# Every sixth ring load of a masked gram kernel begun on ScalarE's queue instead of SyncE's

## The chip, the cores and the metric

The kernel runs on one core of a Trainium2 chip. Its time is the device time of the whole program in microseconds; the time before is the median of three runs.

## The reference

For each of 2048 batch rows b, x[b] is a 40 x 128 matrix (fp32). The reference forms the gram matrix of its 40 rows, weights it with the part of W above the diagonal, and sums it to one number:

```python
mask = jnp.triu(jnp.ones((F, F)), k=1)
gram = jnp.einsum('bfd,bgd->bfg', x, x)
logit = jnp.einsum('bfg,fg->b', gram, W * mask)
return logit[:, None]
```

This is the sum over f, d of x[b, f, d] times (W * mask) x[b] at the same place, and that is how the kernel computes it: a matmul, a product by elements, a sum.

## The kernel before, in words

Three batch rows are stacked on the partitions (K = 3, 120 lanes), a *triple*; there are 682 triples and two batch rows over. `weights` holds W * mask three times on the diagonal of a 120 x 120 matrix. Triples are taken in *groups* of 16 (G): 42 groups (GROUPS) go through a ring, and the 10 triples left, with the two batch rows over, go through `x_end`.

A group passes these engines:

- **SyncE** loads it into one of six slots of `x_ring` (`load`, L114 to L119): 128 rows by 16 triples, each piece 512 B long. The load of group g >= 6 first waits until both products of group g - 6 are done (`multiplied`, L124), as these are the last to read the slot.
- **TensorE** multiplies it with `weights` in four matmuls of 512 columns into one of two halves of PSUM (`group`, L188; the matmul is L186). The profile shows each as two passes. It waits for the load (L203, L207) and, for each half group, for the product of two groups before (L192).
- **VectorE** multiplies the result by elements with the same slot into one of three `products` buffers (PRODS), in two instructions of 8 triples each (`multiply`, L241). Before the first it waits until ScalarE and VectorE have summed group g - 3 (L277, L278), which held the buffer.
- **ScalarE** sums 9 of the 16 triples along d, one instruction each, with the sum as a by-product (`group_sums` and `sums`, L302), and counts `act_summed` per group.
- **GpSimd** halves the other 7 (L165), and VectorE adds up the halves (`sum_halves`, L245) after it has multiplied the next group.

On TensorE, VectorE, GpSimd and ScalarE the first six groups are written out, and the other 36 run in a hardware loop of six groups a turn (ROUNDS = 6). SyncE's program is written out. At the end, matmuls with `batch_ones` add up the lanes of each batch row, and the logits are stored. At the start ScalarE's queue loads the three `w_blocks` pieces (L315), from which VectorE makes `weights`.

The order of the work is set by this program order on each engine and by the semaphores. The change touches SyncE's loop over the loads (L122 to L125) and ScalarE's loop over the groups (L318 to L323).

Of the kernel before, what the change touches and what calls it, by code (L numbers as in the profile page):

```python
# [5 lines left out]
def masked_gram_logit_kernel(nc: bass.Bass, x: bass.AP, w: bass.AP, out: bass.AP):  # L6
# [14 lines left out]
    LANES = K * F  # L21
# [3 lines left out]
    STEPS = 2  # L25
# [3 lines left out]
    RING = 6  # L29
    PRODS = 3  # L30
    FIRST = RING
    ROUNDS = (TRIPLES // G - FIRST) // RING
    GROUPS = FIRST + ROUNDS * RING
    END = TRIPLES - GROUPS * G
# [13 lines left out]
    ALL_LANES = 128  # L48
    TURN = 2 * G
    assert REST and ROUNDS > 1 and SHARED[-1] == len(ENDS) - 1 and FIRST % 2 == 0 and BULK == ROWS * PER  # L50


    x_triples = x[0:K * TRIPLES, :, :].rearrange("(t k) f d -> (k f) t d", k=K)
    x_rows = x.rearrange("b f d -> (b f) d")
# [3 lines left out]
    with ctx:  # L58
        def sb(name, shape):
            return ctx.enter_context(nc.sbuf_tensor(name, shape, fp32))  # L60

        def sem(name):
            return ctx.enter_context(nc.semaphore(name))
# [4 lines left out]
        x_ring = sb("x_ring", [ALL_LANES, RING, G, D])  # L68
# [24 lines left out]
        x_loaded = [sem(f"x_loaded_{s}") for s in range(RING)]  # L93
# [3 lines left out]
        multiplied = sem("multiplied")  # L97
# [11 lines left out]

        block = ctx.enter_context(nc.Block())  # L110

        @block.sync
        def _(sp):
            def load(slot, turn, odd):  # L114
                first_row = (turn * TURN + odd) * LANES
                rows = x_rows[first_row:first_row + TURN * LANES, :]
                sp.dma_start(x_ring[:, slot, :, :],
                             rows.rearrange("(g p) d -> p g d", p=2 * LANES)[0:ALL_LANES, :, :])\
                  .then_inc(x_loaded[slot], 16)  # L119


            for g in range(GROUPS):  # L122
                if g >= RING:
                    sp.wait_ge(multiplied, (g - RING + 1) * STEPS)  # L124
                load(g % RING, g // 2, g % 2)  # L125
            for i, (a, b) in enumerate(ENDS):
                b = min(b, END)
                sp.dma_start(x_end[:, a:b, :], x_triples[:, GROUPS * G + a:GROUPS * G + b, :])\
                  .then_inc(end_loaded[i], 16)

            sp.wait_ge(end_cleared, 1)
            sp.dma_start(x_end[0:REST * F, END, :], x_rest).then_inc(end_loaded[-1], 16)

            sp.wait_ge(logits_ready, 1)
            sp.dma_start(out[0:BULK * K, :].rearrange("(p n) o -> p (n o)", n=PER * K), logits[:, :])\
              .then_inc(stored, 16)

            sp.wait_ge(logits_ready, 2)
            sp.dma_start(out[BULK * K:TRIPLES * K, :].rearrange("(p n) o -> p (n o)", n=K),
                         end_logits[0:TRIPLES - BULK, :]).then_inc(stored, 16)  # L140
            sp.wait_ge(stored, 48)

        @block.gpsimd
        def _(pool):
# [18 lines left out]
            def halve(prods):  # L163

                return nc.gpsimd.tensor_tensor(prods[:, :, 0:D // 2], prods[:, :, 0:D // 2], prods[:, :, D // 2:D],  # L165
                                               ALU.add)

            for g in range(FIRST):
                pool.wait_ge(multiplied, (g + 1) * STEPS)
                halve(products[:, g % PRODS, ON_ACT:G, :]).then_inc(halved, 1)  # L170
            with pool.Fori(0, ROUNDS) as r:  # L171
                for i in range(RING):
                    g = FIRST + i
                    pool.wait_ge(multiplied, (r * RING + g + 1) * STEPS)  # L174
# [8 lines left out]
        def _(pe):  # L183
# [4 lines left out]
            def group(half, slot, multiplied_before):  # L188
                for a, b in HEADS:
                    if a % STEP == 0 and multiplied_before is not None:  # L190

                        pe.wait_ge(multiplied, multiplied_before + a // STEP + 1)  # L192
                    last = columns(y[:, half, a:b, :], x_ring[0:LANES, slot, a:b, :])
                    if b % STEP == 0:
                        last.then_inc(y_ready, 1)
# [5 lines left out]
            pe.wait_ge(weights_ready, 1)  # L201
            for g in range(FIRST):
                pe.wait_ge(x_loaded[g], 16)  # L203
                group(g % 2, g, (g - 2) * STEPS if g >= 2 else None)
            with pe.Fori(0, ROUNDS) as r:
                for i in range(RING):
# [29 lines left out]
        def _(dve):  # L236
# [7 lines left out]
            def sum_halves(prod, turn, odd):  # L244
                nc.vector.tensor_reduce(lane_sums[:, bass.ds(turn * TURN + odd + 2 * ON_ACT, G - ON_ACT, 2)],  # L245
                                        products[:, prod, ON_ACT:G, 0:D // 2], AX.X, ALU.add)\
                  .then_inc(dve_summed, 1)
# [16 lines left out]
            for g in range(FIRST):  # L264
# [5 lines left out]
                if g >= 1:  # L270

                    dve.wait_ge(halved, g)
                    sum_halves((g - 1) % PRODS, (g - 1) // 2, (g - 1) % 2)
            with dve.Fori(0, ROUNDS) as r:
                for i in range(RING):
# [21 lines left out]
        @block.scalar  # L297
        def _(act):
            def sums(prods, triples, first_sum, apart=1):

                for j in range(triples):
                    last = nc.scalar.activation(prods[:, j, :], prods[:, j, :], ACT.Copy,  # L302
                                                accum_out=lane_sums[:, bass.ds(first_sum + j * apart, 1)])
                return last

            def group_sums(prod, group, turn, odd):
                for k in range(-(-ON_ACT // STEP)):
                    a, b = k * STEP, min((k + 1) * STEP, ON_ACT)

                    act.wait_ge(multiplied, group * STEPS + k + 1)  # L310
                    last = sums(products[:, prod, a:b, :], b - a, turn * TURN + odd + 2 * a, apart=2)
                last.then_inc(act_summed, 1)

            for k in range(K):
                act.dma_start(w_blocks[k * F:(k + 1) * F, :].rearrange("g (c f) -> g c f", c=K),  # L315
                             w.rearrange("g (c f) -> g c f", c=1).broadcast_to([F, K, F])).then_inc(w_loaded, 16)

            for g in range(FIRST):  # L318
                group_sums(g % PRODS, g, g // 2, g % 2)
            with act.Fori(0, ROUNDS) as r:  # L320
                for i in range(RING):
                    g = FIRST + i
                    group_sums(g % PRODS, r * RING + g, r * (RING // 2) + g // 2, g % 2)  # L323
            for i, (a, b) in enumerate(ENDS):
                act.wait_ge(end_multiplied, i + 1)
                sums(end_products[:, a:b, :], END_ON_ACT[i], GROUPS * G + a).then_inc(end_act_summed, 1)
            act.wait_ge(logits_ready, 2)
            act.dma_start(out[TRIPLES * K:B, :].rearrange("(p n) o -> p (n o)", p=1),
                          end_logits[TRIPLES - BULK:SUMS - BULK, 0:REST]).then_inc(stored, 16)
# [19 lines left out]
```

## Time and profile before

| What | Value |
|---|---|
| Median of three runs | 171.63 us (170.95 to 171.69) |
| The profiled execution, its own time | 171.47 us |
| Its span, first to last instruction | 169.7 us |
| TensorE busy | 161.8 us, 95% |
| VectorE busy | 127.9 us, 75% |
| ScalarE busy | 118.3 us, 70% |
| DMA | 44.81 MB, mean 264 GB/s over the span |
| Mean granted TensorE clock | 0.992 of full |

The profile is one execution. Busy shares are averages over the whole span, so the start (until the first matmul at 8.3 us) and the tail are in them. Matmuls are pipelined and their ends modelled: a TensorE that is shown as busy may be waiting for data between the passes, and the distance from one group to the next says more than the share.

### The profile page before, as it was taken

What the parts mean: (1) busy time and instruction counts of PE and PEld (TensorE: products, weight loads), DVE (VectorE), ACT (ScalarE), POOL (GpSimd) and SP (SyncE); (2) the same over time, 40 slices, a digit from 0 to 9 for tenths busy, and PEclk for the clock granted to TensorE, in tenths of its full rate; (3) what the DMA queues carried; (4) which work ended last, traced back from release to release, by engine and by line L of the source; (5) the groups of instructions that cost most, each with busy time, mean ns of one, the idle gap of its engine ahead of it and who ended that gap; (6) DMA issues with size and microseconds to landing.
All of it is one profiled execution on the core that took longest, in us unless ns stands there. A gap on an engine that the chain in (4) does not pass through costs nothing.

```text
span 169.7 us, 2563 instructions
## 1 busy us (share of the span) xinstructions
PE 161.8 (95%) x376; PEld 67.7 (40%) x376; DVE 127.9 (75%) x136; ACT 118.3 (70%) x767; POOL 50.2 (30%) x55
## 2 busy tenths in 40 slices
PE   7399999999999999999999999999999999999774
PEld 7334444444434343433334333333333433333334
DVE  0015888887888788888788888788887888887682
ACT  3006788868887777776777776777766777867582
POOL 3002222432243222342222432223432223422230
PEclk9999999999999999999999999999999999999996
DMA  3999999999999999999999999999999999999300
GB/s 104 282 291 289 291 289 293 291 289 290 292 292 291 291 289 290 283 295 290 290 291 289 292 290 290 290 290 291 289 292 289 291 290 291 290 290 238 68 0 2
DMA packets 24062, 44.81 MB, mean 264 GB/s; under 512 B 1273, under 2 KB 2553, under 8 KB 24057
## 3 DMA queue, kind: packets, MB, share of 16 engines
q1 hardware_dynamic: 23665, 44.71, 96.5%
q10 hardware_dynamic: 392, 0.06, 0.2%
q14 instruction: 4, 0.03, 0.1%
q8 instruction: 1, 0.02, 0.0%
HBM read 44.75 MB, written 0.01 MB: 264 GB/s over the span
## 4 chain that ended last, share of the span: by engine, by line
issue 57%; POOL 22%; PE 13%; DMA 4%; DVE 1%; POOLq 1%; ACTq 1%; DVEq 0%
POOL products L165 22%; PE psum L186 12%; DMA w_blocks<-in_L_rec_W_dram 4%; PE psum L226 1%; DVE products L241 1%; POOLq L174 1%; ACTq L315 1%; DVE lane_sums L245 0%; POOLq L171 0%; DVE weights L263 0%; DVE logits L293 0%; DVE end_logits L295 0%; DVEq L262 0%
## 5 line engine op out<-in xcount | busy, mean ns | idle before, releaser
L186 PE MATMUL psum<-x_ring,weights 120*120 120x512 f32 x336 | 152.3, 609 | 3.5 <-DVE weights L263 2.6
L302 ACT ACTIVATE products<-products 120x128 f32<-120x128 f32 x378 | 111.2, 295 | 45.0 <-DVE products L241 45.0
L241 DVE TENSOR_TENSOR products<-psum,x_ring 120x1024 f32<-120x1024 f32 x84 | 102.9, 1225 | 30.9 <-PE psum L186 27.3
L186 PEld LDWEIGHTS psum<-x_ring,weights 120*120 120x120 f32 x336 | 59.8, 185 | 95.5 <-issue 63.7
L165 POOL TENSOR_TENSOR products<-products 120x448 f32<-120x448 f32 x42 | 47.8, 1137 | 114.0 <-DVE products L241 114.0
L302 ACT ACTIVATION_READ_ACCUMULATOR products<-products (+1 forms) x378 | 70.7, 187 | 0.0
L245 DVE TENSOR_REDUCE lane_sums<-products 120x448 f32 (+1 forms) x42 | 25.6, 609 | 0.1
L200 PE MATMUL psum<-zeros 120*120 120x128 f32 x20 | 4.6, 428 | 1.1 <-DVE zeros L260 1.1
L263 DVE TENSOR_TENSOR weights<-w_blocks,mask 120x120 f32<-120x120 f32 x1 | 0.3, 283 | 6.9 <-DMA w_blocks<-in_L_rec_W_dram 6.9
L200 PEld LDWEIGHTS psum<-zeros 120*120 120x120 f32 x20 | 4.3, 320 | 1.1 <-DVE zeros L260 1.1
L226 PE MATMUL psum<-batch_ones,lane_sums 120*112 120x3 f32 x12 | 2.5, 334 | 1.0 <-DVE lane_sums L245 1.0
L226 PEld LDWEIGHTS psum<-batch_ones,lane_sums 120*112 120x112 f32 x12 | 2.4, 287 | 1.6 <-issue 1.6
L302 ACT ACT_TABLE_LOAD x1 | 1.3, 1283 | 2.4 <-issue 2.4
L186 PE MATMUL psum<-x_end,weights 120*120 120x512 f32 (+1 forms) x6 | 2.5, 557 | 0.0
L302 ACT ACTIVATE end_products<-end_products 120x128 f32<-120x128 f32 x5 | 1.5, 304 | 0.7 <-DVE end_products L284 0.7
L284 DVE TENSOR_TENSOR end_products<-psum,x_end 120x512 f32<-120x512 f32 (+1 forms) x3 | 1.9, 637 | 0.0
L186 PEld LDWEIGHTS psum<-x_end,weights 120*120 120x120 f32 x6 | 1.1, 183 | 1.5 <-issue 1.5
L165 POOL TENSOR_TENSOR end_products<-end_products 120x128 f32<-120x128 f32 x2 | 0.9, 456 | 0.9 <-DVE end_products L284 0.9
L302 ACT ACTIVATION_READ_ACCUMULATOR end_products<-end_products 120x1 f32 x5 | 0.9, 187 | 0.0
L293 DVE COPY logits<-psum 112x18 f32<-112x18 f32 x1 | 0.2, 177 | 1.0 <-PE psum L226 1.0
L257 DVE TENSOR_REDUCE lane_sums<-end_products 120x2 f32<-120x128 f32 (+1 forms) x3 | 0.9, 324 | 0.0
L260 DVE MEMSET zeros<- 120x128 f32 x1 | 0.2, 165 | 0.9 <-PEq L338 0.9
(14 smaller groups left out, 2.4 us busy)
## 6 DMA issues: line engine op xcount, KB each, us to landing
x_ring<-in_r_x_dram SPq DMA_DIRECT2D x42, 0.5 KB, 10.6
x_end<-in_r_x_dram SPq DMA_DIRECT2D x2, 240.0 KB, 7.8
x_end<-in_r_x_dram SPq DMA_DIRECT2D x1, 120.0 KB, 4.8
w_blocks<-in_L_rec_W_dram ACTq DMA_DIRECT2D x3, 18.8 KB
x_end<-in_r_x_dram SPq DMA_DIRECT2D x1, 40.0 KB, 5.1
out_dram<-logits SPq DMA_DIRECT2D x1, 7.9 KB
out_dram<-end_logits ACTq DMA_DIRECT2D x1, 0.0 KB
out_dram<-end_logits SPq DMA_DIRECT2D x1, 0.1 KB
```

The costliest lines, as they stand in the source:

```text
L165: return nc.gpsimd.tensor_tensor(prods[:, :, 0:D // 2], prods[:, :, 0:D // 2], prods[:, :, D // 2:D], ALU.add)
L174: pool.wait_ge(multiplied, (r * RING + g + 1) * STEPS)
L186: return nc.tensor.matmul(into, weights[:, :], moving, start=True, stop=True)
L200: nc.tensor.matmul(y[:, 1, 0, :], zeros[:, 0:LANES], zeros[:, :], start=True, stop=True)
L226: last = nc.tensor.matmul(totals[:, i * K:(i + 1) * K], by_row[:, i, :], batch_ones[:, :], start=True, stop=True)
L241: nc.vector.tensor_tensor(products[:, prod, a:b, :], y[:, half, a:b, :], x_ring[0:LANES, slot, a:b, :], ALU.mult).then_inc(multiplied, 1)
L245: nc.vector.tensor_reduce(lane_sums[:, bass.ds(turn * TURN + odd + 2 * ON_ACT, G - ON_ACT, 2)], products[:, prod, ON_ACT:G, 0:D // 2], AX. ...
L257: nc.vector.tensor_reduce(lane_sums[:, GROUPS * G + a:GROUPS * G + b], end_products[:, a:b, 0:width], AX.X, ALU.add).then_inc(end_dve_summ ...
L263: nc.vector.tensor_tensor(weights[:, :], w_blocks[:, :], mask[:, :], ALU.mult).then_inc(weights_ready, 1)
L284: nc.vector.tensor_tensor(end_products[:, a:b, :], y_end[i], x_end[:, a:b, :], ALU.mult).then_inc(end_multiplied, 1)
L302: last = nc.scalar.activation(prods[:, j, :], prods[:, j, :], ACT.Copy, accum_out=lane_sums[:, bass.ds(first_sum + j * apart, 1)])
L315: act.dma_start(w_blocks[k * F:(k + 1) * F, :].rearrange("g (c f) -> g c f", c=K), w.rearrange("g (c f) -> g c f", c=1).broadcast_to([F, K ...
```

## The change

Loads of slot 5 (groups 5, 11, 17, 23, 29, 35 and 41) are begun by ScalarE; SyncE skips them. The first of them stands on ScalarE's queue right behind the w_blocks DMAs. The load of group g + 6 stands behind the sums of group g, with a wait for both products of group g, as SyncE had it. ScalarE's loop of six groups a turn becomes a program written out for all 42 groups. The function `load` moves out of SyncE's program and takes the queue as an argument.

```diff
+    ACT_SLOT = RING - 1
...
+        def load(queue, slot, group):
+            first_row = (group // 2 * TURN + group % 2) * LANES
+            rows = x_rows[first_row:first_row + TURN * LANES, :]
+            queue.dma_start(x_ring[:, slot, :, :],
+                            rows.rearrange("(g p) d -> p g d", p=2 * LANES)[0:ALL_LANES, :, :])\
+                 .then_inc(x_loaded[slot], 16)
...
             for g in range(GROUPS):
+                if g % RING == ACT_SLOT:
+                    continue
                 if g >= RING:
                     sp.wait_ge(multiplied, (g - RING + 1) * STEPS)
-                load(g % RING, g // 2, g % 2)
+                load(sp, g % RING, g)
...
-            for g in range(FIRST):
+            load(act, ACT_SLOT, ACT_SLOT)
+            for g in range(GROUPS):
                 group_sums(g % PRODS, g, g // 2, g % 2)
-            with act.Fori(0, ROUNDS) as r:
-                for i in range(RING):
-                    g = FIRST + i
-                    group_sums(g % PRODS, r * RING + g, r * (RING // 2) + g // 2, g % 2)
+                if g % RING == ACT_SLOT and g + RING < GROUPS:
+
+                    act.wait_ge(multiplied, (g + 1) * STEPS)
+                    load(act, ACT_SLOT, g + RING)
```

ScalarE's program at its start, before; 54 ACTIVATE instructions are the sums of six groups, and the loop's first sums follow, each with an instruction that works out its place:

```order
-L315 DMA w_blocks<-in_L_rec_W_dram 40x3x40 x3
-L302 ACT_TABLE_LOAD
-L302 ACTIVATE products,lane_sums<-products 120x128 x54
-L320 UNCONDITIONAL_BRANCH
-L320 ISA
-L302 ISA
-L302 ACTIVATE products,lane_sums<-products 120x128
```

And with the change, where L116 is the DMA of `load` and L304 the sums:

```order
+L317 DMA w_blocks<-in_L_rec_W_dram 40x3x40 x3
+L116 DMA x_ring<-in_r_x_dram 128x16x128
+L304 ACT_TABLE_LOAD
+L304 ACTIVATE products,lane_sums<-products 120x128 x54
+L116 DMA x_ring<-in_r_x_dram 128x16x128
+L304 ACTIVATE products,lane_sums<-products 120x128 x54
```

A ring load now stands ahead of the table load, and another between each two blocks of 54 sums.

SyncE's program from its first load to the first store, before and with the change:

```order
-L117 DMA x_ring<-in_r_x_dram 128x16x128 x42
-L128 DMA x_end<-in_r_x_dram 120x4x128 x2
-L128 DMA x_end<-in_r_x_dram 120x2x128
-L132 DMA x_end<-in_r_x_dram 80x128
...
+L116 DMA x_ring<-in_r_x_dram 128x16x128 x35
+L130 DMA x_end<-in_r_x_dram 120x4x128 x2
+L130 DMA x_end<-in_r_x_dram 120x2x128
+L134 DMA x_end<-in_r_x_dram 80x128
```

Seven loads have left, and the loads of x_end follow the load of group 40 directly.

## Rows read from the trace of the kernel before

**Rows 1.** The page's busy shares, DMA slices and queues.

```profile
span 169.7 us, 2563 instructions
...
PE 161.8 (95%) x376; PEld 67.7 (40%) x376; DVE 127.9 (75%) x136; ACT 118.3 (70%) x767; POOL 50.2 (30%) x55
...
DMA  3999999999999999999999999999999999999300
...
q14 instruction: 4, 0.03, 0.1%
```

**Rows 2.** Stretches: window, length, busy per engine, PEclk, DMA share, GB/s.

```profile
3.40:4.20 0.80, 0.80 (x5) 0.80 (x5) 0.00 (x0) 0.31 (x1) 0.00 (x0) 1.00 1.00 367
...
6.30:7.00 0.70, 0.00 (x0) 0.00 (x0) 0.00 (x0) 0.00 (x0) 0.00 (x0) 1.00 1.14 282
...
57.00:100.00 43.00, 43.00 (x97) 16.42 (x96) 35.43 (x37) 32.62 (x216) 13.64 (x12) 1.00 1.05 290
```

**Rows 3.** Chain that ended last: start, us, what; halvings of groups 6, 7, 14, 15, 20, 35, 41.

```profile
36.47 1.14 POOL products L165
...
39.89 1.13 POOL products L165
...
64.36 1.13 POOL products L165
...
67.96 1.14 POOL products L165
...
85.99 1.14 POOL products L165
...
140.20 0.07 POOL products L165
...
162.89 1.15 POOL products L165
```

**Rows 4.** SyncE's queue: line L117, waits, and the issues of loads 0, 40, 41.

```profile
L117 SPq DMA_DIRECT2D x_ring<-in_r_x_dram x42: 847/3137/3827, 0.9 to 145.9; - x42
...
DMA to landing us min/median/max: 6.7/10.6/11.8
...
SPq L117 <- DVE products L241: 0.6, 3, 0.2
...
0.87 0.85 SPq L117 DMA_DIRECT2D x_ring<-in_r_x_dram  x1
...
142.42 3.08 SPq L117 DMA_DIRECT2D x_ring<-in_r_x_dram  x1
...
145.95 3.41 SPq L117 DMA_DIRECT2D x_ring<-in_r_x_dram  x1
```

**Rows 5.** w_blocks: its issues; packets of ScalarE's queue in 3.8 to 5.6, 6.3 to 7.0.

```profile
0.81 1.59 ACTq L315 DMA_DIRECT2D w_blocks<-in_L_rec_W_dram  x3
...
q10 hardware_dynamic: 125, 0.02, 7.0%
...
q10 hardware_dynamic: 130, 0.02, 17.9%
```

**Rows 6.** ScalarE's sums (line), and timeline of one group; VectorE's first products.

```profile
L302 ACT ACTIVATE products<-products x378: 292/293/311, 13.4 to 163.6; 120x128 f32<-120x128 f32 x189
...
84.33 0.31 ACT L302 ACTIVATE products<-products 120x128 f32<-120x128 f32 x1 [0.89 <-DVE products L241]
...
86.89 0.19 ACT L302 ACTIVATION_READ_ACCUMULATOR products<-products  x1
...
82.97 1.22 DVE L241 TENSOR_TENSOR products<-psum,x_ring 120x1024 f32<-120x1024 f32 x1
...
93.81 1.22 DVE L241 TENSOR_TENSOR products<-psum,x_ring 120x1024 f32<-120x1024 f32 x1
```

**Rows 7.** Timeline of TensorE from 157 us on.

```profile
157.86 3.69 PE L186 MATMUL psum<-x_ring,weights 120*120 120x512 f32 x8 [0.98 <-DMA x_ring<-in_r_x_dram]
161.38 2.52 PE L186 MATMUL psum<-x_end,weights 120*120 120x512 f32 x6
```

More of the change, by code:

```diff
@@ L110, in masked_gram_logit_kernel @@
         block = ctx.enter_context(nc.Block())
+        def load(queue, slot, group):
[4 more added lines that the diff above has]
+                 .then_inc(x_loaded[slot], 16)
         @block.sync
         def _(sp):
[L114 to L119, printed above, removed]
             for g in range(GROUPS):
+                if g % RING == ACT_SLOT:
+                    continue
                 if g >= RING:
                     sp.wait_ge(multiplied, (g - RING + 1) * STEPS)
-                load(g % RING, g // 2, g % 2)
+                load(sp, g % RING, g)
             for i, (a, b) in enumerate(ENDS):
```

## Prediction

> **What bounds the kernel now.** I read the busy shares first, then the table of stretches, the chain of waits, SyncE's queue, and last the tail. The shares [rows 1] name two candidates: TensorE is busy for 95% of the span, and the DMA engines stand at nine tenths in nearly every slice. The table of stretches [rows 2] tells them apart: from 57 us on the DMA share is 1.05 (packets overlap a little) at a constant 290 GB/s. A ring load is 128 x 16 x 512 B = 1.05 MB, so at 290 GB/s one takes 3.62 us. The chain [rows 3] gives the period of a group through GpSimd's halving: groups 6 and 7 start it at 36.47 and 39.89, 3.42 us apart; two later ones at 64.36 and 67.96, 3.60 us apart. So TensorE needs some 3.43 us for a group, and sets the pace only while it has loads in store; once these are used up, the DMA's 3.6 us do. The tail agrees [rows 7]: the last group's matmuls, at 157.86, wait 0.98 us for a ring load, and then the passes over x_end start at 161.38 without a wait.
>
> Is it SyncE's queue that holds the loads back? Its rows [rows 4] say no: the first load is issued in 0.85 us, the median one in 3.14 us, and SyncE waited only 0.6 us in all for a slot. An instruction that can take 0.85 us and later takes 3.1 to 3.4 is being pushed back by a full queue behind it. The 10.6 us from issue to landing are nearly three loads' time: about two loads are always queued ahead. The slots are no limit either: group 35's products were ready at 140.20 [rows 3], and its slot's next load was begun at 145.95 [rows 4], 5.8 us later.
>
> **The change, part by part.**
>
> *Seven of 42 loads leave SyncE (slots' groups 5, 11 and so on to 41).* The bytes are the same, and SyncE's issue time is not the bound, so this is worth 0 by itself. What SyncE still issues moves up by a place, and from then on the slot wait may show: there are 5.8 us before it does.
>
> *The first load on ScalarE's queue* follows the three w_blocks DMAs, ahead of the table load. ScalarE does nothing until its first sum at 13.4 us [rows 6], so even an issue of 7 us is covered. It takes DMA time from loads 1 to 4, up to 3.6 us; that eats the store which lets TensorE run at 3.43, but the time at which all bytes are in stays, so 0 at the end.
>
> *Six loads between ScalarE's sums.* The added wait is already met, because the ninth sum of a group needs the same second half. Queued behind the issue are the next group's sums, and VectorE waits for those three groups later: the group that VectorE starts at 82.97 is summed by 87.08 (86.89 + 0.19), and its product buffer is needed at 93.81 [rows 6]. Slack 6.7 us. The price of an issue is not in the trace for a full queue from ScalarE. Lower bound: 0.85 us, the first ring load on an empty queue [rows 4]. Upper: two issuers that share a full queue, 2 x 3.41 = 6.8 us. I take some 5, nearer the upper, since the queue is full in this stage. ScalarE idles 0.89 us per group [rows 6], 5.3 us per six groups, so 5 us is recovered before the next one; cost 0, up to 1.5 us a round at the upper bound.
>
> *The program written out.* 378 sums in place of 54 and a loop of 54. The instruction queue has 0.1% of the DMA time now [rows 1]; times 378/108 that is 0.35%, at most 0.4 us; I take 0.1.
>
> *The order in which loads arrive.* This is the term that decides. In the kernel before, one queue delivers the loads in the order of use. Now ScalarE begins load g + 6 as soon as it has summed group g, at 87.08 for the group whose halving starts at 85.99, so 1.1 us after the halving's start. For group 35 that is about 141.3, against 145.95 on SyncE, and before SyncE begins load 40 at 142.42 [rows 3, 4, 6]. Load 41 is then ahead of load 40, or beside it. TensorE needs 40 first. Load 40 lands at 142.42 + 10.6 = 153.0 now; behind a whole other load it lands 3.6 us later, at 156.6, and if the last loads drag as 41 does now (11.8 instead of 10.6) at 157.8. Group 41's data then lies ready, but TensorE must spend 3.43 us on group 40 first: it starts group 41 at 160.1 (156.6 + 0.1 + 3.43; load 41 landed at 157.75 and was used 0.1 us later [rows 4, 7]) to 161.3, against 157.86. That is +2.3 to +3.5 us. The same thing happens at each of the earlier six, but there it only uses up a lead: TensorE falls about 3 us behind the DMA once and gains back 0.17 us per group. If that lag is still 3 us at group 35, ScalarE begins load 41 at about 144.3, load 40 is delayed by only a third of a load, and load 41 shares the queue with x_end instead; the lag itself then stands in the sum, less what is regained: about +1.7. Between 1.7 and 3.5 I take 2.6, the middle, because neither case is nearer to what the rows show.
>
> How the queues mix rests on w_blocks [rows 5]. The three issues are over by 2.40, yet the second DMA's packets run between 3.8 and 5.6 and the third's between 6.3 and 7.0, when load 0, issued 0.87 to 1.72, is through. What ScalarE begins is served behind what SyncE began earlier. The Trainium skill, "DMA: Bandwidth & Descriptors", in the section on queues, rings and completion order, has each DMA engine alternate between queue rows packet by packet. By that rule load 41 would take half the engines from its start, always finish before load 40, and the term would be 3.5 and the time 175.1. The third w_blocks DMA speaks against an even alternation here, so I keep the row.
>
> **Sum.** The profiled execution took 171.47 us (span 169.7), 0.16 below the median of 171.63. 171.47 + 0.1 + 2.6 = **174.2 us**. Own range of this case: 171.47 + 1.7 = 173.2 to 171.47 + 0.4 + 3.5 + 1.5 for a ScalarE that is held too long in its last round = 176.9.
>
> **Rivals.**
>
> *Two queues move more than one.* For: from 3.4 to 4.2 us the engines moved 367 GB/s [rows 2], so 290 is not all they can do. Against: in 6.3 to 7.0, with packets of both queues, the sum is 282. If loads did run at 367 GB/s while both queues hold some, two loads would take 5.7 us instead of 7.2, which saves 1.5 us in each six, more than the 6 x 0.17 = 1.0 that TensorE can use. From group 7 on TensorE would then set the pace: 39.89 + 34 x 3.43 = 156.5 for group 41's halving instead of 162.89 [rows 3], 6.4 us less: 165.1, or 168 if it comes in the second half only. I put 166.5. It decides if the mean over 57 to 150 us rises above 305 GB/s (290 x 3.60/3.43). Chance 0.20.
>
> *Order kept, nothing gained.* If the lag lets ScalarE's loads fall into their old places, only the sequencer's time is saved, 7 x 3.5 us of a queue that isn't the bound: 171.5, range 170.8 to 172.3. The Trainium skill says the same in "DMA: Bandwidth & Descriptors", under the section that issuing engines are not separate DMA queues: all run on the same 16 engines, and more issuers save only the time to initiate. Chance 0.15.
>
> *ScalarE becomes the bound.* If an issue holds it for 6.8 us and more, each round of six lacks 1.5 us: six rounds, 9 us, less the 6.7 us of slack, on top of the order term: 176.5 to 179. VectorE would then be seen waiting for ScalarE's sums. Against: the more it is late, the emptier the queue. Chance 0.07.
>
> **Chances and range.** Forecast 0.58, then 0.20, 0.15, 0.07. A measurement of this kernel can tell about 0.5% (0.9 us) from no change. Faster by more than that: 0.20. Slower: 0.58 + 0.07 = 0.65. Within: 0.15. The range leaves out most of the first rival and the upper half of the last: 169.8 to 176.9.
>
> **What would show it.** Right: DMA at 290 GB/s after 57 us, seven issues on ScalarE's queue of several us each, TensorE waiting for a ring load by 2 to 4 us just before each group of slots 3, 4 or 0 rather than 0.17 in each group, and group 41's matmuls starting at 159.5 to 161.4 right behind group 40's, with no wait. Wrong: a DMA rate above 305 GB/s and halvings 3.43 us apart up to the end (first rival); group 41 still waiting for its load at 158 (second); VectorE idle on ScalarE (third).

## The result and the profile after

The changed kernel takes 179.84 us (median of 4 runs, 179.48 to 181.19) against 171.42 for the kernel before on the same chip: ratio 1.0501, 95% interval 1.0473 to 1.0529. It is 5% slower, 8.4 us, where 2.6 us (174.2 us) were forecast. The profiled execution took 179.87 us; its span is 178.1 us.

The page's span, busy shares and instruction queue, which answer to [rows 1]:

```profile
span 178.1 us, 2154 instructions
...
PE 160.7 (90%) x376; PEld 70.1 (39%) x376; DVE 127.1 (71%) x136; ACT 118.5 (67%) x774; POOL 50.2 (28%) x55
...
q14 instruction: 8, 0.06, 0.1%
```

TensorE, VectorE, ScalarE and GpSimd are busy as long as before, to within 1.1 us; TensorE stands still longer. The instruction queue, over which program code is fetched, has 8 packets where it had 4 of 8 KB: a very short one at the start and seven of 8 KB. The stretches, with the columns of [rows 2]:

```profile
57.00:100.00 43.00, 40.89 (x96) 17.06 (x95) 34.54 (x37) 32.06 (x214) 13.63 (x12) 1.00 1.05 290
100.00:150.00 50.00, 47.28 (x111) 19.78 (x110) 40.44 (x42) 37.66 (x251) 15.87 (x14) 1.00 1.04 285
...
160.80:165.90 5.10, 5.08 (x8) 2.18 (x9) 1.22 (x1) 0.17 (x1) 0.00 (x0) 0.67 0.02 6
```

The two queues together move 290 GB/s, no more than one did, and 285 later. In the last row TensorE's granted clock is 0.67 on the mean: for a part of these 5.1 us it ran at the lower of its two levels, 1.2 GHz. The chain, as [rows 3], with the halvings of groups 33, 34, 39, 40 and 41:

```profile
137.01 1.14 POOL products L167
...
142.05 1.14 POOL products L167
...
159.22 1.13 POOL products L167
...
167.49 1.14 POOL products L167
...
170.92 1.15 POOL products L167
```

Groups now come 3.43 us apart (41 after 40), except that each group of slot 4 is late: 34 comes 5.04 us after 33, and 40 comes 8.27 us after 39. TensorE's timeline shows what it waits for (the part from 137 us on; the last idle time is before group 40):

```profile
137.02 20.86 PE L188 MATMUL psum<-x_ring,weights 120*120 120x512 f32 x48 [1.35 <-DVE products L243]
160.82 8.77 PE L188 MATMUL psum<-x_ring,weights 120*120 120x512 f32 x16 [2.94 <-DMA x_ring<-in_r_x_dram]
169.42 2.52 PE L188 MATMUL psum<-x_end,weights 120*120 120x512 f32 x6
```

Six groups pass without a gap, then the wait, and so on. (The first wait is put down to VectorE, but it fits a load: load 34, begun at about 122.0, took 14.8 us to land, and TensorE goes on at 137.02.) The issues, which answer to [rows 4], with loads 40 and 41 last; SPq and ACTq are the DMA issues of SyncE and ScalarE, and MOVE_SHAPE is an instruction that stands ahead of each issue:

```profile
SPq L116 <- DVE products L243: 7.0, 9, 1.6
...
L116 SPq DMA_DIRECT2D x_ring<-in_r_x_dram x35: 830/3142/5733, 0.9 to 144.4; - x35
L116 ACT MOVE_SHAPE x_ring<-in_r_x_dram x7: 24/24/242, 2.4 to 145.4; - x7
L116 ACTq DMA_DIRECT2D x_ring<-in_r_x_dram x7: 702/704/852, 2.7 to 145.5; - x7
...
x_ring<-in_r_x_dram SPq DMA_DIRECT2D x1, 0.5 KB, 16.3
...
x_ring<-in_r_x_dram ACTq DMA_DIRECT2D x1, 0.5 KB, 13.0
```

ScalarE's issues take 0.70 us each, while SyncE's still take 3.1 and up to 5.7. SyncE now waits for slots, 7.0 us in nine waits instead of 0.6 in three. Load 40, begun at 144.4, lands 16.3 us later, at 160.7; load 41, begun after it at 145.5, lands at 158.5. The packets of the two queues (q1 is SyncE's, q10 ScalarE's) between 149.4 and 151.9 show how:

```profile
q10 hardware_dynamic: 344, 0.70, 101.8%
q1 hardware_dynamic: 11, 0.02, 3.1%
```

In this stretch load 41 is carried almost alone, and SyncE's load 40 stands behind it; from 152.6 to 155.4 SyncE's queue has 359 packets and ScalarE's 49. SyncE had begun load 40 1.1 us earlier and was still pushing it in when load 41 was begun. The Trainium skill, "DMA: Bandwidth & Descriptors", section on queues, rings and completion order, has each DMA engine alternate between queue rows packet by packet; 344 packets against 11 show no alternation in this stretch.

### The profile page after: what moved, and what is told of

Same layout as the page of the kernel before. It is cut to its first block, busy times and chain, and to the rows that moved or that the text cites. A ratio compares the mean times of both kernels' runs of the same rounds, so it can differ in the third digit from the quotient of the medians.

```text
span 178.1 us, 2154 instructions
## 1 busy us (share of the span) xinstructions
PE 160.7 (90%) x376; PEld 70.1 (39%) x376; DVE 127.1 (71%) x136; ACT 118.5 (67%) x774; POOL 50.2 (28%) x55
## 4 chain that ended last, share of the span: by engine, by line
issue 58%; POOL 21%; PE 10%; DMA 7%; DVE 1%; POOLq 1%; SPq 1%
POOL products L167 21%; PE psum L188 8%; DMA x_ring<-in_r_x_dram 7%; PE psum L228 1%; DVE products L243 1%; SPq L116 1%; POOLq L176 1%; DVE lane_sums L247 0%; POOLq L173 0%; DVE logits L295 0%; DVE end_logits L297 0%
## 5 line engine op out<-in xcount | busy, mean ns | idle before, releaser
L304 ACT ACTIVATE products<-products 120x128 f32<-120x128 f32 x378 | 111.2, 295 | 51.9 <-DVE products L243 51.9
L188 PEld LDWEIGHTS psum<-x_ring,weights 120*120 120x120 f32 x336 | 62.2, 188 | 101.1 <-issue 84.6
L167 POOL TENSOR_TENSOR products<-products 120x448 f32<-120x448 f32 x42 | 47.8, 1137 | 122.0 <-DVE products L243 122.0
L304 ACT ACTIVATION_READ_ACCUMULATOR products<-products 120x1 f32 x378 | 70.5, 187 | 0.0
L304 ACT ACTIVATE end_products<-end_products 120x128 f32<-120x128 f32 x5 | 1.5, 303 | 0.8 <-DVE end_products L286 0.7
L116 ACT MOVE_SHAPE x_ring<-in_r_x_dram x7 | 0.4, 55 | 2.4 <-issue 2.4
L304 ACT ACTIVATION_READ_ACCUMULATOR end_products<-end_products 120x1 f32 x5 | 0.9, 186 | 0.0
## 6 DMA issues: line engine op xcount, KB each, us to landing
x_end<-in_r_x_dram SPq DMA_DIRECT2D x2, 240.0 KB, 11.8
```

The costliest lines, as they stand in the source:

```text
L116: queue.dma_start(x_ring[:, slot, :, :], rows.rearrange("(g p) d -> p g d", p=2 * LANES)[0:ALL_LANES, :, :])\
L188: return nc.tensor.matmul(into, weights[:, :], moving, start=True, stop=True)
```

## The experiments

I had three theories. *Order*: load g + 6 is served ahead of load g + 5, and TensorE pays for it. *Fetch*: the written-out program must be fetched, and the fetches go over DMA engines that carry the loads (the profile counts the instruction queue, q14, among the queues of these 16 engines). *Sharing*: two queues side by side cost something by themselves.

### ScalarE's program written out, nothing else

```diff
-            for g in range(FIRST):
+            for g in range(GROUPS):
                 group_sums(g % PRODS, g, g // 2, g % 2)
-            with act.Fori(0, ROUNDS) as r:
...
```

> The kernel before with nothing changed but ScalarE's program written out for all 42 groups; all loads stay on SyncE. Order theory (what costs is that load g+6 is served ahead of load g+5): no cost here, 171.4 us, within 0.5%. Fetch theory (the written-out program's instruction fetches of 8 KB, 0.445 us each, 7 in the span instead of 4, keep one DMA engine from the loads): the last loads land 1.3 us later, 172 to 173 us. Sharing theory (what costs is that two queues share the DMA engines): 171.4 us.

173.93 us, ratio 1.0146 (1.0121 to 1.0172), 2.4 us slower: the fetch theory, and more than it said. All loads are on SyncE here, in the old order. TensorE's timeline, and stretches of this kernel:

```profile
77.94 25.23 PE L186 MATMUL psum<-x_ring,weights 120*120 120x512 f32 x56 [0.58 <-DMA x_ring<-in_r_x_dram]
103.77 25.21 PE L186 MATMUL psum<-x_ring,weights 120*120 120x512 f32 x56 [0.60 <-DMA x_ring<-in_r_x_dram]
129.57 25.16 PE L186 MATMUL psum<-x_ring,weights 120*120 120x512 f32 x56 [0.59 <-DMA x_ring<-in_r_x_dram]
155.32 3.69 PE L186 MATMUL psum<-x_ring,weights 120*120 120x512 f32 x8 [0.59 <-DMA x_ring<-in_r_x_dram]
...
102.00:104.00 2.00, 1.40 (x4) 0.42 (x3) 1.51 (x2) 1.25 (x9) 0.07 (x1) 1.00 1.05 290
104.00:106.00 2.00, 2.00 (x5) 0.78 (x5) 1.18 (x3) 1.49 (x11) 1.13 (x1) 1.00 0.89 219
...
128.00:130.00 2.00, 1.41 (x4) 0.43 (x3) 1.51 (x2) 1.44 (x10) 0.00 (x0) 1.00 1.02 281
130.00:132.00 2.00, 2.00 (x6) 0.92 (x5) 1.19 (x3) 1.30 (x10) 1.14 (x1) 1.00 0.91 227
```

The instruction queue has one packet each in 74 to 75.5, 100 to 101, 126 to 127 and 152 to 153 us, where the kernel before has none. From 2.3 to 2.8 us after the start of each, TensorE stands still for 0.58 to 0.60 us, waiting for a ring load; together that is 2.36 us, the whole price. The rate dips to 219 and 227 GB/s only behind such a stop: while TensorE loses its 0.6 us (1.40 and 1.41 of 2.00 us busy) it is 290 and 281. So TensorE waits for one load that lands late, and not for a lower rate. A fetch at 141.4 us leaves no stop here; the kernel before has one too, at 140, without a stop. The last ring load is used at 160.16 instead of 157.86 [rows 7], 2.3 us late:

```profile
160.16 3.69 PE L186 MATMUL psum<-x_ring,weights 120*120 120x512 f32 x8 [1.15 <-DMA x_ring<-in_r_x_dram]
163.69 2.52 PE L186 MATMUL psum<-x_end,weights 120*120 120x512 f32 x6
```

### The order mended: one group later, the last load on SyncE, and both

```diff
-                if g % RING == ACT_SLOT and g + RING < GROUPS:
+                if (g - 1) % RING == ACT_SLOT and g >= 1 and g - 1 + RING < GROUPS:
...
-                    act.wait_ge(multiplied, (g + 1) * STEPS)
-                    load(act, ACT_SLOT, g + RING)
+                    act.wait_ge(multiplied, (g - 1 + 1) * STEPS)
+                    load(act, ACT_SLOT, g - 1 + RING)
```

> The changed kernel, but ScalarE begins load g+6 after the sums of group g+1 instead of group g, one group (3.6 us) later: behind SyncE's load g+5 by the old times (load 41 at about 145 us, load 40 issued from 142.4 to 145.5). Order theory: the wait before every load of slot 4 and the late end go, 171.4 to 173 us. Sharing theory: two queues still hold loads side by side, so 178 to 180 us as in the changed kernel. Fetch theory: the order's gain less 1.3 us, 172.7 to 174.

174.81 us, ratio 1.0193 (1.0168 to 1.0218): five of the 8.4 us are gone. ScalarE still begins seven loads; they only come 3.6 us later. That speaks against the sharing theory as the main cause. It is 0.8 above the expectation with fetches.

```diff
-                if g % RING == ACT_SLOT:
+                if g % RING == ACT_SLOT and g < GROUPS - 1:
...
-                if g % RING == ACT_SLOT and g + RING < GROUPS:
+                if g % RING == ACT_SLOT and g + RING < GROUPS - 1:
```

> The changed kernel, but the last of ScalarE's ring loads (group 41) is begun by SyncE behind load 40, as before; the other six stay on ScalarE. Order theory: TensorE's lag by group 39 stays (its halving at 159.2 instead of 154.6), but groups 40 and 41 follow at 3.43 us each, so the halving of group 41 comes at 166.1 instead of 170.9 and the time is 175.0 us. Sharing theory: one of seven shared loads less, 178.5 us.

176.14 us, ratio 1.0271 (1.0246 to 1.0296). The last load alone carried 3.7 of the 8.4 us; I had expected 4.8. By the rows it carried that: x_end's matmuls start at 164.53, 4.89 us earlier than in the changed kernel. But at the end SyncE waits 2.0 us for the last store instead of 0.9, and an instruction fetch at 172.6 us falls into that wait. The lag of the six others stays. Both edits together:

> The changed kernel with both repairs of the order: ScalarE begins its loads one group later, and load 41 is begun by SyncE behind load 40. Order plus fetch theory: only the written-out program's price is left, 173.9 us as in the run that changed nothing else, up to 174.5 with what lag remains. Sharing theory (two queues side by side cost by themselves): 175.5 us or more.

175.90 us, ratio 1.0288 (1.0240 to 1.0335). This misses the 173.9 of order plus fetch, and by the number it is the sharing theory's. The trace splits the 2.0 us over the run with the program alone:

```profile
160.79 3.69 PE L188 MATMUL psum<-x_ring,weights 120*120 120x512 f32 x8 [0.95 <-DMA x_ring<-in_r_x_dram]
...
171.36 0.31 SPq L141 DMA_DIRECT2D out_dram<-end_logits  x1
...
q14 instruction: 1, 0.01, 0.9%
```

Load 41 is used at 160.79, 0.63 us after the 160.16 there. And between the last store's issue, over at 171.67, and the end at 174.2 lie 2.5 us, instead of 1.3 before (168.39 to 169.7), with an instruction fetch in that stretch. So at most 0.6 us is left for two queues side by side; that was not taken apart further.

### The order alone, on one queue

The six pairs of slots 4 and 5 from load 10 on (11 before 10, up to 41 before 40) swapped on SyncE, in the kernel before:

```diff
-            for g in range(GROUPS):
+            order = list(range(GROUPS))
+            for g in range(RING + 4, GROUPS, RING):
+                order[g], order[g + 1] = g + 1, g
+            for g in order:
```

> The kernel before with all loads on SyncE and ScalarE's loop kept, but SyncE issues each load of slot 5 ahead of the load of slot 4 before it (11 before 10, up to 41 before 40). Order theory: TensorE waits before each group of slot 4 and at the end has group 40 still to do after load 40, so 175 to 178 us (order 3.4, clock 1.6 at the end, 0 to 2 for lag and slot waits). Sharing theory and fetch theory: one queue and the old program, 171.4 us.

174.79 us, ratio 1.0190 (1.0165 to 1.0215). One queue, the old program, and 3.2 us lost: the order does it. SyncE waited 13.2 us for slots in this run, and the last ring load was still used at 157.97, only 0.11 us later than before. Now the same with `range(GROUPS - 2, GROUPS, RING)`, so that load 41 before load 40 is the only swap:

> The kernel before with all loads on SyncE and one pair alone swapped: load 41 is issued ahead of load 40. Order theory: the earlier swaps only use up a lead, so the whole price is at the end: load 40 lands when load 41 used to (157.8), and groups 40 and 41 then follow, +3.4 us, 174.9 us. If TensorE's wait of some 4.6 us before group 40 also lowers its clock, as the 2.9 us wait in the changed kernel did, another 1.6 us: 176.5 us, slower than with all pairs swapped. Rival (the price is a lag that builds up over all rounds): one seventh of it, 172 us.

177.00 us, ratio 1.0327 (1.0292 to 1.0362). One swapped pair costs more than six. TensorE's end and its clock in this run:

```profile
149.73 3.69 PE L189 MATMUL psum<-x_ring,weights 120*120 120x512 f32 x8
158.05 8.77 PE L189 MATMUL psum<-x_ring,weights 120*120 120x512 f32 x16 [4.63 <-DMA x_ring<-in_r_x_dram]
166.66 2.53 PE L189 MATMUL psum<-x_end,weights 120*120 120x512 f32 x6
...
158.00:163.00 5.00, 4.95 (x8) 2.18 (x9) 1.22 (x1) 0.00 (x0) 0.00 (x0) 0.66 0.09 20
```

and with all six pairs swapped:

```profile
157.97 7.12 PE L189 MATMUL psum<-x_ring,weights 120*120 120x512 f32 x16 [1.56 <-DMA x_ring<-in_r_x_dram]
164.93 2.52 PE L189 MATMUL psum<-x_end,weights 120*120 120x512 f32 x6
```

In both the last load to land is used when it always was (158.05 and 157.97; 157.86 before), and two groups follow it instead of one. With one swap TensorE stood still for 4.63 us before them, its mean clock in the next 5 us was 0.66, and the two groups took 8.77 us; with six swapped it had fallen behind earlier, waited 1.56 us only, kept its clock, and took 7.12. The difference of 1.65 us is the clock. The start of x_end moves by 5.28 us from 161.38: 0.19 for landing, 3.43 for a group, 1.65 for the clock.

The same on ScalarE's queue: the kernel before with load 41 alone begun there after group 35, and ScalarE's loop kept.

```diff
+            act.wait_ge(multiplied, (GROUPS - RING) * STEPS)
+            load(act, RING - 1, GROUPS // 2 - 1, 1)
+            for g in range(GROUPS - RING, GROUPS):
+                group_sums(g % PRODS, g, g // 2, g % 2)
```

> The kernel before with only load 41 on ScalarE's queue, begun after the sums of group 35; ScalarE keeps its loop (groups 0 to 35 in it, the last six written out, so the program has the old length). Order theory: as with the last pair swapped on SyncE, 174.9 to 176.5 us. Sharing theory: one shared load of seven, 0.4 us, 172 us. Fetch theory: nothing, 171.5 us.

175.87 us, ratio 1.0242 (1.0208 to 1.0277): the number of the order theory, without a longer program. The path is another one:

```profile
153.13 13.71 PE L185 MATMUL psum<-x_ring,weights 120*120 120x512 f32 x24 [3.54 <-DMA x_ring<-in_r_x_dram]
166.67 2.52 PE L185 MATMUL psum<-x_end,weights 120*120 120x512 f32 x6
```

Load 41, begun at 140.42, landed at 151.6, ahead of load 39 as well, which SyncE had begun at 138.8 and which landed at 153.0. TensorE waited 3.54 us before group 39, not 40, and then ran three groups in 13.71 us, on a mean clock of 0.50 from 153 to 158. That x_end starts at 166.67, as with the one swapped pair (166.66), is in part chance. ScalarE's loads inside its loop for all rounds were not tried.

### Whose fetches, and when

TensorE's program written out (its loop replaced in the same way):

> The kernel before with TensorE's program written out for all 42 groups instead of ScalarE's; ScalarE keeps its loop and all loads stay on SyncE. Fetch theory: the price belongs to the instruction fetches and not to ScalarE; some 540 instructions more are about four fetches of 8 KB more in the span, at 0.5 to 0.6 us each as the run with ScalarE's program written out showed, so 173.5 to 174 us, and the instruction queue's packets in the span rise by 3 to 5. Rival (ScalarE's own program gets slower when written out): 171.5 us.

171.87 us, ratio 1.0023 (1.0003 to 1.0042). The expectation failed: the instruction queue's packets of 8 KB stayed at 4, and TensorE's program came in two more packets of 16 KB on another queue (q8, 3 instead of 1). One of them, at 106.8 us, is followed by a stop of TensorE of 0.32 us, and the last ring load is used 0.32 us later than before, at 158.18; the other, at 160.8, comes after that. VectorE's written out:

> The kernel before with VectorE's program written out for all 42 groups instead of ScalarE's; ScalarE keeps its loop and all loads stay on SyncE. Fetch theory (the price hangs on the 8 KB fetches of the instruction queue that the loads' slowest DMA engine also serves, whichever engine's program they are for): one or two fetches more in the span than the four of before, 0.45 us each if late in the span and up to 1 us more if one falls into the last load, so 172.0 to 173.5 us, with a dip in the DMA rate behind each. Rival (only ScalarE's program matters): 171.5 us.

171.41 us, ratio 1.0002 (0.9988 to 1.0017), again with 4 fetches. The fetches that I had expected did not come, so this run says nothing on what a late one costs. ScalarE's and GpSimd's first six groups taken into their loops:

> The kernel before with ScalarE's and GpSimd's first six groups taken into their loops (seven turns of six groups); nothing else. Fetch theory: about one 8 KB fetch less in the span, so 0.4 to 0.6 us faster, 171.0 us, at the edge of what can be told. Order and sharing theories: no change, 171.5 us.

171.46 us, ratio 0.9997 (0.9977 to 1.0016), with 3 fetches up to 150 us instead of 4 and one at 164, behind the last ring load. One early fetch less gains nothing. Half of ScalarE's program written out (three turns of the loop, then groups 24 to 41):

> The kernel before, all loads on SyncE, with ScalarE's groups 0 to 5 and 24 to 41 written out and groups 6 to 23 in its loop (three turns). Fetch theory: the fetches of 8 KB at 75 us (and one more) that the run with ScalarE's whole program written out had go, those near 100, 126 and 152 us stay; the 290 GB/s dip after those alone, and the time is 1.2 to 1.9 us above before, 172.7 to 173.4 us. Rival (ScalarE's pace, or something else that is there from the first written-out group on): half of 2.4, 172.7, but with dips that follow no fetch.

174.24 us, ratio 1.0144 (1.0101 to 1.0187), two runs near 173.35 and two above 175. In the profiled one (175.38) TensorE waited 1.82 us for the last load, at 160.08, and ran it on a mean clock of 0.68, in 5.38 us instead of 3.69. These 1.69 us are about what lies between the two pairs of runs; that the faster two kept their clock is not shown. Up to 150 us TensorE stops twice, for 0.59 us each, behind the two fetches, at 104 and 130 us, that the kernel before does not have, and nowhere else:

```profile
75.00:103.00 28.00, 28.00 (x63) 10.59 (x61) 23.13 (x24) 21.18 (x140) 9.09 (x8) 1.00 1.05 290
103.00:110.00 7.00, 6.41 (x16) 2.58 (x16) 5.39 (x6) 5.18 (x36) 2.27 (x2) 1.00 1.02 285
110.00:129.00 19.00, 19.00 (x44) 7.31 (x43) 15.49 (x17) 14.21 (x93) 5.68 (x5) 1.00 1.03 289
129.00:135.00 6.00, 5.41 (x13) 2.12 (x13) 4.68 (x5) 4.97 (x34) 2.27 (x2) 1.00 0.96 266
```

So the stops go with single fetches of the written-out part. But lateness alone does not make one: the kernel before and all runs with their loads on SyncE alone also fetch 8 KB between 140 and 142 us, and TensorE does not stop behind it in any of them. Whether only ScalarE's program does it was still open; hence a pair on GpSimd, ten memsets of an unused tile behind each halving, written out or in the loop:

```diff
+                for j in range(FILL):
+                    pool.memset(scratch[:, g * FILL + j:g * FILL + j + 1], 0.0)
```

> The kernel before with GpSimd's program written out for all 42 groups and ten memsets of one column of an unused tile behind each halving; ScalarE keeps its loop, all loads stay on SyncE. Some 430 instructions more are three to four fetches of 8 KB more on the instruction queue, in time with the groups. Fetch theory: as with ScalarE written out, 290 GB/s dips of some 0.4 us behind each of the later ones, 173 to 174 us. Rival (the price belongs to ScalarE's program alone): 171.5 us.

> The control to the run with fillers written out: the same ten memsets behind each halving, but GpSimd keeps its loop, so that its program is fetched once. Fetch theory: 171.5 us, within 0.5%, and no more fetches than before. Rival (the memsets themselves cost something): as in the run with the fillers written out.

Written out: 172.73 us, ratio 1.0074 (1.0055 to 1.0092), with 8 fetches. In the loop: 171.34 us, ratio 0.9984 (0.9965 to 1.0003), with 5, the one more at 30 us. The same work on another engine costs 1.3 us when it is written out and fetched, and nothing when it loops. Here the fetch that shows is the one at 152.8 us: TensorE stops for 0.73 us before group 40, and the last load is late:

```profile
154.50 3.69 PE L184 MATMUL psum<-x_ring,weights 120*120 120x512 f32 x8 [0.73 <-DMA x_ring<-in_r_x_dram]
159.05 3.69 PE L184 MATMUL psum<-x_ring,weights 120*120 120x512 f32 x8 [0.86 <-DMA x_ring<-in_r_x_dram]
```

It is used at 159.05 instead of 157.86, and that is the price. The fetches at 68.6 and 112.6 left no such stop, while ScalarE's near 100 and 126 did. Why some fetches stop TensorE and others do not was not settled, as the trace doesn't tell which of the 16 DMA engines a fetch runs on.

### A version that beats both

The last ring load drags in the kernel before, 11.8 us instead of 10.6 [rows 4], while x_end's small packets run. The three x_end loads made of 128 rows, as the ring's are:

```diff
-        x_end = sb("x_end", [LANES, ENDW, D])
+        x_end = sb("x_end", [ALL_LANES, ENDW, D])
...
-                sp.dma_start(x_end[:, a:b, :], x_triples[:, GROUPS * G + a:GROUPS * G + b, :])\
+                first = (GROUPS * G + a) * LANES
+                sp.dma_start(x_end[:, a:b, :], bass.AP(x_rows.tensor, x_rows.offset + first * D,
+                                                       [[D, ALL_LANES], [LANES * D, b - a], [1, D]]))\
```

> The kernel before with the three loads of x_end made of 128 rows as the ring's loads are (8 lanes more than are used), so that their packets are 2048 B instead of 512 B; all on SyncE, in the old order. If the last ring load drags (11.8 us instead of 10.6) because x_end's small packets share the way with its last engine, it lands about 1.1 us earlier and the time is 170.4 us; if the drag has another cause, 171.5 us.

170.59 us, ratio 0.9948 (0.9930 to 0.9965): 0.5% faster than the kernel before, as expected. The issue of load 41, and TensorE's end:

```profile
x_ring<-in_r_x_dram SPq DMA_DIRECT2D x1, 0.5 KB, 10.7
...
160.44 2.53 PE L187 MATMUL psum<-x_end,weights 120*120 120x512 f32 x6
```

The load lands after 10.7 us, and x_end's matmuls start 0.94 us earlier. But the packets did not grow, as the expectation had it: the page counts 1360 packets from 512 B up to 2 KB, and 1280 before. What changed is the rate at which they run, from 155 to 157 us 287 to 288 GB/s where the kernel before has 177 and 193. So the rows count, 128 or 120, and not the packet's size; why they do is not shown.

## Why the prediction was wrong

**Right: what bounds the kernel, and that a second queue adds no rate.** 290 GB/s after 57 us, so the first rival falls. The Trainium skill, "DMA: Bandwidth & Descriptors", section that issuing engines are not separate DMA queues, says as much, and the trace agrees with 290 GB/s; but that several issuers "only save the time on the sequencer" is not all that changes here, since the second queue also changes the order.

**Right in kind, too small: the order.** I took 2.6 us between 1.7 and 3.5. A whole group after the last load is 3.43, shown by both runs with swapped pairs. The step that failed in it is the rule read from w_blocks, "What ScalarE begins is served behind what SyncE began earlier", and with it the halving of the term for a lag, in which ScalarE's load would fall back into its place: load 41 overtook load 40 although it was begun 1.1 us after it. The waits before the earlier groups of slot 4 were 0.71 to 1.90 us, not 2 to 4.

**Wrong: "The program written out ... I take 0.1".** It cost 2.4 us alone. I had spread the fetches over 16 DMA engines (and 0.35% of the span is 0.6 us, not 0.4). In the run with the program alone four fetches are each followed by a stop of 0.58 to 0.60 us, in which TensorE waits for one late load. That the fetch holds up the part of the load that shares a DMA engine with it fits this, but is not shown, and other late fetches left no stop.

**Wrong: "the time at which all bytes are in stays".** The last ring load is used at 160.82 instead of 157.86, 2.96 us later; load 40, forecast to land at 156.6 to 157.8, landed at 160.7. 2.30 of it is there with the program written out alone; 0.66 is left. I had named SyncE's slot waits as the thing to come next, without a price; they rose to 7.0 us, but 13.2 us of them moved the last load by only 0.11 us with six pairs swapped, and with both order edits they are 2.5 us and 0.63 us stays. What is left is two queues side by side, or where the fetches fall with them; the two were not told apart.

**Missing: TensorE's clock.** After the 2.94 us wait, groups 40 and 41 took 8.77 us instead of 7.12, on a mean granted clock of 0.67 in the first 5.1 us. The prediction had no term for it.

**Wrong but harmless: 5 us for an issue on ScalarE.** It took 0.70, below even the lower bound of 0.85; the full queue held SyncE alone. VectorE never waited for ScalarE, so the third rival falls too.

The sum by rows: x_end's matmuls start at 169.42 instead of 161.38, 8.04 us later = 2.96 (landing) + 3.43 (a group) + 1.65 (clock). Another 0.4 us comes after the last store's issue, where 178.1 - 176.4 = 1.7 stands against 1.3.

## What to carry to other kernels

Where the DMA engines set the pace, as here with 290 GB/s on one queue and on two, do not expect rate from a second queue, and ask whether its loads overtake ones that are needed sooner: at the end that cost a whole step of the consumer here, 3.43 us. Do not take a written-out program as free in such a kernel: ScalarE's cost 2.4 us, GpSimd's with ten memsets a group 1.3, and VectorE's, without a fetch more, nothing; look in the trace for a stop behind each fetch. Price a longer wait of TensorE before its last work with the clock that it may lose, 1.65 us here.

## What the runs showed of the hardware

- A ring load's issue took 0.70 us on ScalarE's queue in the kernel in which SyncE's took 3.1 us (median) to 5.7 us for the same form.
- A load begun 1.1 us later on the other queue was carried ahead of the one that SyncE was still pushing, 344 packets to 11 in 2.5 us. With one load alone on ScalarE's queue, begun 1.6 us after SyncE's load 39, it landed 1.4 us ahead of that one too.
- Four fetches of 8 KB for ScalarE's program were each followed, 2.3 to 2.8 us later, by a wait of 0.58 to 0.60 us for a load and, behind the wait, by a dip of the rate, to 219 and 227 GB/s behind the second and third. A fetch near 140 us, which the kernel before has as well, was not. Behind one of 16 KB for TensorE's program the wait was 0.32 us.
- While loads of 120 rows in packets of 512 B ran, from 155 to 157 us, the rate was 177 to 193 GB/s; with 128 rows in packets of the same size it was 287 to 288.
- After waits of 2.94, 4.63 and 1.82 us TensorE's mean clock in the next 5.0 to 5.3 us was 0.67, 0.66 and 0.68; after 3.54 us it was 0.50. After one of 1.56 us the next two groups ran at full speed, and so they did after one of 1.90 us before group 10 of the changed kernel (1.00 from 48.7 to 53.7). So the length of the wait alone does not tell whether the clock falls.
